# A four-layer graph network on one core: features turned by pairs of tiles, the norms' row by transposes, some half reciprocals on VectorE

### What is the reference?

```python
def layer0(h):   # alike in all: e = where(adj > 0, e, -big)
    Wh = h @ W
    e = leaky_relu((Wh @ a[:64])[:, :, None] + (Wh @ a[64:])[:, None, :], 0.2)
    y = elu(softmax(mask(e), -1) @ Wh + h @ W_res)
    return layernorm(y) * gamma + beta
def layer1(x):
    s = x @ W1 + b1
    e = leaky_relu((s @ a1 + ba1)[:, None, :] + (s @ a2 + ba2)[:, :, None], 0.01)
    return elu(softmax(mask(e), 1) @ s)
def layer2(x):   # four heads, averaged
    e = leaky_relu(q @ k.T / 8, 0.2)
    return leaky_relu(mean_over_heads(softmax(mask(e), -1) @ v), 0.2)
def layer3(x):   # n: norms of the rows
    return softmax(mask(beta * (x @ x.T) / (n @ n.T + bias)), 1) @ x
for layer in (layer0, layer1, layer2, layer3):
    x = layernorm(x + layer(x))
```

### What does the change do?

- Except for the cosine layer, two tiles of nodes are turned by one transpose of 128 columns: even tiles land in partitions 0 to 63, odd ones in 64 to 127, each once. There are 8 transposes in two units in place of 32 products with the identity in four. All that reads the turned features takes the columns in that even-odd order, the mask included, which is now written by two instructions in that order, and the head-bias products alternate between the halves and between two banks.
- The row of norms for the cosine stage is made by 16 transposes of a broadcast column. The diagonal matrix on VectorE and the product with ones go.
- In 5 of 32 cosine tiles (numbers 8, 13, 20, 25, 30) the second half of the reciprocal is made by VectorE: one scaling and four reciprocals of 256 columns, spread over four tiles.
- Layer 0's finish goes without ScalarE's relu: max(exp(min(x, 0)) - 1, x).
- In the first batch of layer 0, VectorE evicts three of four chunks of transposed probabilities, ScalarE one (two and two before).
- Slots of units and of finish steps are laid out anew; some units go to ScalarE; in the heads stage most units come behind the tile's transposes; one wait of the loads for the next pair goes with the diagonal.

```diff
-        UNITS = (12, 12, 9, 8)
-        STEPS = (31, 17, 17, 14)
+        UNITS = (10, 10, 7, 8)
+        STEPS = (30, 17, 17, 14)
...
+        def tile_at(c):
+
+            return c // 8 * 8 + c % 4 * 2 + c // 4 % 2
+
+        def spot(t):
+
+            return t // 8 * 8 + t % 2 * 4 + t % 8 // 2
+
+        def every_other(v, b):
+
+            return v.rearrange("p (g m u) d -> p g u m d", g=2, u=2)[:, b // 2, b % 2]
...
         FINISH_SLOTS = (
-            (0, 1, 1, 2, 2, 3, 4),
+            (0, 1, 1, 3, 3, 4, 5),
             (8, 9, 9, 10, 11, 12, 13, 14, 15, 16, 17, 19, 20, 21, 22),
-            (3, 3, 4, 4, 5, 6, 7, 8, 10, 12, 12, 14, 14, 15, 15),
+            (3, 3, 4, 4, 5, 8, 9, 10, 12, 14, 14, 16, 16, 17, 17),
             (5, 6, 6, 7, 8, 9, 10, 11, 12),
             (1, 2, 3, 4, 5, 6, 7, 8, 9),
             (6, 7, 8, 9, 10, 11, 12),
             (3, 4, 5, 8, 9, 9, 12),
-            (8, 9, 10, 11, 12, 13, 17),
+            (7, 8, 8, 11, 12, 13, 17),
         )
...
         UNIT_SLOTS = (
-            (11, 12, 13, 14, 18, 19, 20, 24, 25, 29, 30, 31),
-            (23, 23, 24, 24, 25, 25, 28, 28, 29, 29, 30, 30),
-            (17, 18, 19, 20, 22, 23, 24, 25, 26, 27, 29, 32),
-            (14, 15, 17, 18, 20, 21, 22, 23, 24),
-            (16, 18, 20, 22, 24, 50, 50, 52, 54),
-            (17, 19, 21, 23, 51, 53, 61, 62),
-            (11, 14, 15, 17, 19, 23, 26, 27),
-            (16, 17, 18, 19, 20, 21, 23, 24, 25, 28, 29, 30),
+            (13, 14, 16, 17, 18, 23, 24, 28, 29, 30),
+            (24, 24, 25, 25, 28, 28, 29, 29, 30, 30),
+            (19, 20, 22, 23, 24, 25, 26, 27, 29, 32),
+            (15, 18, 20, 21, 22, 23, 24),
+            (18, 22, 24, 50, 50, 52, 54),
+            (17, 18, 20, 22, 50, 52, 60, 61),
+            (11, 14, 15, 18, 20, 22, 25, 26),
+            (19, 20, 21, 22, 24, 25, 26, 29, 29, 30),
         )
-        UNITS_BY_ACT = ((0, 2, 4, 6), (0, 1, 2, 4, 6), (), (), (), (7,), (), ())
+        UNITS_BY_ACT = ((0, 2, 3, 4, 5), (0, 2, 4), (), (), (), (2, 7), (1,), ())
...
-            dve.tensor_scalar(mask[:, n // T, n % T, :].bitcast(U16), edge_slot(n).bitcast(U16), 257.0, -NO_EDGE,
-                              ALU.subtract, ALU.mult, saturate=False).then_inc(adj_used, 1)
+            into = mask[:, n // T, n % T, :].bitcast(U16).rearrange("p (g u m i) -> p g m u i", g=2, u=2, m=4)
+            pairs = edge_slot(n).bitcast(U16).rearrange("p (g m u i) -> p g m u i", g=2, m=4, u=2)
+            dve.tensor_scalar(into[:, 0], pairs[:, 0], 257.0, -NO_EDGE, ALU.subtract, ALU.mult, saturate=False)
+            dve.tensor_scalar(into[:, 1], pairs[:, 1], 257.0, -NO_EDGE, ALU.subtract, ALU.mult,
+                              saturate=False).then_inc(adj_used, 1)
...
-            if u < 4:
+            if u < (2, 2, 2, 4)[layer]:
...
                 for i in range(4):
+                    if layer != COSINE:
+                        t = 8 * u + 2 * i
+                        two = nodes[:, s, t:t + 2, :].rearrange("p t d -> p (t d)")
+                        mm = pe.transpose(ps[:, at + i * P:at + (i + 1) * P], two, ident[:])
+                        continue
                     for up in range(2):
                         mm = pe.matmul(ps[up * D:(up + 1) * D, at + i * P:at + (i + 1) * P], nodes[:, s, 4 * u + i, :],
                                        ident[:], start=True, stop=True)
...
+                c = (u - 2) % 4
+                rows, half = slice(c % 2 * D, (c % 2 + 1) * D), c // 2 * BANK
+                pe.wait_ge(*out_by_unit[k, c // 2])
+                if u < 6:
+                    mm = pe.matmul(ps[:, at:at + BANK], (wide0, wide1)[layer][rows, :],
+                                   feat_t[rows, s, half:half + BANK], start=True, stop=True)
+                else:
+                    weights = (w0_sb[rows, D:2 * D + 1], w1_sb[rows, 0:D + 1])[layer]
+                    for i in range(4):
+                        mm = pe.matmul(ps[:, at + i * P:at + i * P + D + 1],
+                                       feat_t[rows, s, half + i * P:half + (i + 1) * P], weights, start=True, stop=True)
+            elif layer == ATTEND and u == 2:
+                for q in range(2):
                     pe.wait_ge(*out_by_unit[k, q])
-                for t in range(T):
-                    mm = pe.matmul(ps[:, at + t * HEADS:at + (t + 1) * HEADS], feat_t[0:D, s, t * P:(t + 1) * P],
-                                   wv_sb[0:D, C:C + HEADS], start=True, stop=True)
+                for i in range(T // 2):
+                    for up in range(2):
+                        rows = slice(up * D, (up + 1) * D)
+                        to = (at, second)[up] + i * HEADS
+                        mm = pe.matmul(ps[:, to:to + HEADS], feat_t[rows, s, i * P:(i + 1) * P],
+                                       wv_sb[rows, C:C + HEADS], start=True, stop=True)
...
                 if u == 4:
-                    pe.wait_ge(diag_made, k // PAIR * 2 + s + 1)
-                mm = pe.matmul(ps[:, at:at + BANK], ones[:], diag[:, chunk], start=True, stop=True)
+                    pe.wait_ge(normed, k // PAIR * 2 + s + 1)
+                for i in range(4):
+                    t = 4 * (u - 4) + i
+                    mm = pe.transpose(ps[:, at + i * P:at + (i + 1) * P], norms[:, s, t:t + 1].to_broadcast([P, P]),
+                                      ident[:])
...
-
-        def diag_vector(dve, k):
-
-            dve.wait_ge(normed, k // PAIR * 2 + k % 2 + 1)
-            dve.tensor_tensor(diag.rearrange("p (t i) -> p t i", t=T), ident[:].unsqueeze(1).to_broadcast([P, T, P]),
-                              norms[:, k % 2, :].unsqueeze(2).to_broadcast([P, T, P]), ALU.mult).then_inc(diag_made, 1)
-
...
+                    dve.wait_ge(finished, at + 2)
+                    dve.scalar_tensor_tensor(tmp_a[:], tmp_a[:], -1.0, mixed[:, s], ALU.add, ALU.max).then_inc(finished, 1)
...
-                if f == 0:
-                    act.wait_ge(r_added, (k // PAIR * 2 * (1 + HEADS) + s + 1) * (T // FOLD))
-                    act.activation(tmp_b[:], mixed[:, s], ACT.Relu).then_inc(finished, 1)
-                elif f == 1:
...
         CHUNKS = {False: ((0, 4), (4, 4), (8, 4), (12, 4)), True: ((0, 4), (4, 4), (8, 4), (12, 4))}
-        BY_ACT = {False: (1, 3), True: (0,)}
...
-                2 * T * len(per_tile[False]) if heads else 0)
+        BY_ACT = {False: ((1,), (1, 3)), True: ((0,), (0,))}
+        BY_DVE = {False: ((0, 2, 3), (0, 2)), True: ((1, 2, 3), (1, 2, 3))}
...
                         rows = slice(up * D, (up + 1) * D)
-                        mm = pe.matmul(ps[:, S0 + col:S0 + col + BANK], query[rows, head % 2, t * P:(t + 1) * P],
-                                       feat_t[rows, s, col:col + BANK], start=True, stop=True)
+                        mm = pe.matmul(ps[:, S0 + col:S0 + col + BANK], query[rows, head % 2, spot(t) * P:(spot(t) + 1) * P],
+                                       feat_t[rows, s, hf * BANK:(hf + 1) * BANK], start=True, stop=True)
...
+                    r.side(side_tensor, pe, n, 1)
                 if n >= FOLD and n % FOLD == 3:
                     turn_back(n // FOLD - 1)
...
+        BEGUN = {8: 3, 13: 8, 20: 15, 25: 20, 30: 25}
+        ORDER = tuple(BEGUN)
+        PIECES = 4
+        inverse = folded_in[:, :]
         c_edges = sem("c_edges")
...
                     act.wait_ge(normed, r.q * 2 + s + 1)
-                act.activation(dst, query[:, s, :], ACT.Ln, bias=cos_cols[:, 1:2],
+                cols = slice(0, HALF if n in BEGUN else N)
+                act.activation(dst[:, cols], query[:, s, cols], ACT.Ln, bias=cos_cols[:, 1:2],
                                scale=norms[:, s, t:t + 1]).then_inc(c_ln, 1)
                 act.wait_ge(c_ln, r.l0 + n + 1)
-                act.activation(dst, dst, ACT.Exp, scale=-1.0).then_inc(c_recip, 1)
+                act.activation(dst[:, cols], dst[:, cols], ACT.Exp, scale=-1.0).then_inc(c_recip, 1)
 
...
                 at = r.bank(n, hf)
                 cols = slice(hf * HALF, (hf + 1) * HALF)
-                dve.tensor_tensor_reduce(probs_t[:, n % GROUP, cols], ps[:, at:at + HALF], r.recip(n)[:, cols],
+                factor = r.recip(n)[:, cols]
+                if hf == 1 and n in BEGUN:
+                    dve.wait_ge(c_inverse, (r.q * len(ORDER) + ORDER.index(n) + 1) * PIECES)
+                    factor = inverse
+                dve.tensor_tensor_reduce(probs_t[:, n % GROUP, cols], ps[:, at:at + HALF], factor,
...
+
+            def invert(n):
+
+                for i, m in enumerate(ORDER):
+                    s, t = m // T, m % T
+                    piece = n - BEGUN[m]
+                    if not 0 <= piece < PIECES:
+                        continue
+                    if piece == 0:
+                        if i > 0:
+                            dve.wait_ge(c_used, r.used(ORDER[i - 1], 1))
+                        else:
+                            dve.wait_ge(r_folded, r.rows_before // FOLD)
```

(93 more changed lines are left out.)

145 lines of the change are left out of this document (70 added, 75 removed).

### Where does the old version spend its time?

The page is one execution under the profiler, slowest core; times in us unless marked ns, Lnnn a source line. Parts: engine busy times, 40 slices in busy tenths (PEclk is TensorE's granted clock), DMA queues, the critical chain, the costliest instruction groups (busy, mean ns, idle before and its releaser), DMA issues. The chain is left out here.

```text
span 5409.7 us, 89943 instructions
## 1 busy us (share of the span) xinstructions
PE 5029.6 (93%) x36012; PEld 2985.2 (55%) x36012; DVE 4120.7 (76%) x7049; ACT 4605.9 (85%) x4883; POOL 92.8 (2%) x144
## 2 busy tenths in 40 slices
PE   6889999999879999999988999999997899999997
PEld 5546666654554665665455466665545546666543
DVE  5887778776788777877688877777768887777765
ACT  6888888889988788888998878888899887888888
POOL 0000000000000000000000000000000000000000
PEclk9999999999989999999998999999999999999999
DMA  5200000001410000000151000000015000000000
GB/s 55 23 1 1 1 1 1 1 1 16 48 16 1 1 1 1 1 1 1 16 53 11 1 1 1 1 1 1 1 18 56 7 1 1 1 1 1 1 1 9
DMA packets 55390, 48.50 MB, mean 9 GB/s; under 512 B 38208, under 2 KB 38592, under 8 KB 54976
## 3 DMA queue, kind: packets, MB, share of 16 engines
q0 software_dynamic: 18432, 33.56, 7.2%
q1 hardware_dynamic: 36544, 9.18, 0.8%
HBM read 139.20 MB, written 4.19 MB: 27 GB/s over the span
## 5 line engine op out<-in xcount | busy, mean ns | idle before, releaser
L1006 DVE COPY turned<-ps 128x512 f32<-128x512 f32 x1792 | 1138.4, 685 | 694.0 <-PE ps L777 692.7
L777 PEld LDWEIGHTS ps<-ident,probs 128*128 128x128 f32 x10240 | 1123.0, 143 | 621.3 <-issue 389.4
L777 PE MATMUL ps<-ident,probs 128*128 128x128 f32 x10240 | 1309.3, 282 | 137.5 <-ACT probs L890 125.6
L881 ACT ACTIVATE probs<-ps,head_bias 128x1024 f32<-128x1024 f32 x1024 | 1137.0, 1111 | 341.3 <-PE ps L751 331.4
L890 ACT ACTIVATE probs<-probs,lowest 128x2048 f32<-128x2048 f32 x640 | 1285.7, 2009 | 7.6 <-DVE lowest L984 7.4
L791 PE MATMUL ps<-turned,nodes 128*64 128x256 f32 x10240 | 1251.5, 387 | 2.5 <-ACT folded_in L911 2.5
L751 PE MATMUL ps<-feat_t,query 64*128 64x512 f32 x4096 | 1025.5, 615 | 3.5 <-DVE lowest L1280 2.1
L791 PEld LDWEIGHTS ps<-turned,nodes 128*64 128x64 f32 x10240 | 684.5, 137 | 392.6 <-issue 114.9
L994 DVE CUSTOM_DVE_ANT_0 probs<-probs,mask,lowest 128x1024 f32<-128x1024 f32 x512 | 657.7, 1285 | 75.4 <-DVE lowest L994 1.5
L994 DVE CUSTOM_DVE_ANT_0 probs<-probs,mask 128x1024 f32<-128x1024 f32 x512 | 622.6, 1216 | 5.3 <-ACT probs L881 5.3
L751 PEld LDWEIGHTS ps<-feat_t,query 64*128 64x128 f32 x4096 | 371.4, 188 | 437.3 <-issue 417.3
(11 more groups left out here) (145 smaller groups left out, 3839.1 us busy)
## 6 DMA issues: line engine op xcount, KB each, us to landing
adj_in<-in_adj POOLq DMA_DIRECT2D x128, 256.0 KB, 5.1
nodes<-in_x SPq DMA_DIRECT2D x8, 512.0 KB, 5.0
out<-tmp_a SPq DMA_DIRECT2D x8, 512.0 KB, 3.8
wv_sb<-in_wv SPq DMA_DIRECT2D x2, 64.0 KB, 2.2
probs<-in_wq_t SPq DMA_DIRECT2D x2, 64.0 KB, 2.3
probs<-in_wk_t SPq DMA_DIRECT2D x2, 64.0 KB, 2.5
probs<-in_bv SPq DMA_DIRECT2D x1, 128.0 KB, 3.2
w_sb<-in_w SPq DMA_DIRECT2D x2, 32.0 KB, 2.1
```

The lines of the kernel that those rows point to most:

```text
L777: mm = pe.transpose(ps[:, at + u * P:at + (u + 1) * P], probs[:, r.slot(n), j * P:(j + 1) * P], ident[:])
L881: act.activation(probs[:, r.slot(n), cols], ps[:, S0 + hf * HALF:S0 + (hf + 1) * HALF], ACT.Prelu, bias=head_bias[:, s, t, head:head + 1], ...
L1006: dve.tensor_copy(turned[:, p % 2, j0:j0 + size, (n % 2) * P:(n % 2 + 1) * P], ps[:, at:at + size * P].rearrange("p (a b) -> p a b", a=siz ...
```

### How long did it take before?

| what | before |
| --- | --- |
| median of three runs | 5,416.24 us |
| the profiled execution: time, span | 5,411.53 us, 5,409.7 us |
| busy: PE, ScalarE (ACT), VectorE (DVE) | 5,029.6, 4,605.9, 4,120.7 us |
| layer 0 stage of the second pair, 1,376 to 1,474 us: PE, DVE, ACT busy | 76.59, 79.31, 87.87 us of 98 |
| its second batch, 1,474 to 1,571 us | 82.28, 83.59, 86.77 us of 97 |
| heads stage of that pair, 1,722 to 2,110 us | 384.29, 294.42, 318.83 us of 388 |
| heads: from one exponential to the next, plain tile; with one turning unit | 5.73; 6.60 us |
| L1217, the exponential of the reciprocal, mean | 1,910 ns |
| L1020 and L1262, VectorE's reciprocal of 8 columns and of 1, mean | 198 and 156 ns |
| L902 and L1006, eviction of a 128x512 chunk by ScalarE and by VectorE, mean | 605 and 685 ns |

### What did the forecast say?

TensorE was taken to bound the heads stage, ScalarE the cosine stage, with ScalarE and VectorE nearly level in layer 0. Heads 13, cosine 6, layer 0 1 and line 2 make 22 us a pair, 88 in all: 5,330 us, range 5,288 to 5,378.

### What happened to the run time?

The edit saved 2.8% of the run time.

| what | before | after |
| --- | --- | --- |
| median on the same chip, four runs each | 5,416.11 us | 5,262.58 us |
| span of the profiled execution | 5,409.7 us | 5,261.2 us |
| ratio after to before | | 0.9716 (95%: 0.9704 to 0.9727) |

What follows compares the result with a forecast made beforehand.

Steps and rivals of the forecast that it cites:

- Layer 0: Layer 0: moved evacuation takes 9.7 us from ScalarE, gives VectorE 11; engines nearly level, so about 1 us a pair.
- The relu pass: Layer 0: its removal was counted only within that stage's gain of about 1 us a pair, with no size of its own.
- The norms' row: Heads stage: TensorE stands 3.21 us for VectorE's diagonal, ScalarE 6.26 us behind; new transposes wait for nobody, about 7 us.
- The head-bias products: Heads stage: two exponentials stand 6.7 us too far apart; alternating halves and banks halves the loss, about 4 us.
- the line stage: Line stage: fewer copies give 2 us a pair.
- Turning by pairs: Heads stage: turning a chunk costs 0.9 us each; two transposing units in place of four save about 2 us.
- The cosine stage: Cosine stage, ScalarE's: half reciprocals in five tiles save some 9 us, one more ScalarE unit takes 1.3; 6 us a pair.
- The way to slower: Layer 0 and cosine stage: VectorE becomes the limit, costing 20 us a pair, 5,436 us; chance of slower 0.06.

### Why was the prediction right in direction and too small in size?

The prediction said faster, by 86 us; the change gave 153.5 us. The main cause of the outcome is that TensorE no longer waits for VectorE's diagonal matrix: making the norms' row by transposes, alone in the kernel before, took the time from 5,414.0 to 5,366.3 us, 47.7 us. The other parts, each undone alone in the changed kernel, were worth: moving a chunk of layer 0's first batch from ScalarE to VectorE 27.1 us, half reciprocals on VectorE 24.3, alternating the head-bias products between the halves 21.0, no relu pass 18.0; the four undone together cost 88.9 us. Of the 65 us that the forecast missed, layer 0 has 38, the line stage 11, the cosine stage 6 and the heads stage 3, by the stages' lengths; the rest lies outside them.

Point by point, four pairs each:

- **Layer 0, forecast 4 us, measured 42.1 us by the stages' lengths. This is the step that failed**: it said that ScalarE and VectorE "were nearly level" there, so that moving a chunk's eviction from one to the other would give about 1 us a pair. They were not level. In the stage's first batch the windows before gave ScalarE 87.87 us and VectorE 79.31 of 98, and the forecast added up a move of 9.7 against 11 us over the whole batch, start-up stalls included. In its last twelve tiles ScalarE was full (62.42 of 62.68 us) and VectorE had a sixth of the time free (52.18). A tile's work moved off the full engine counts at once; the other's longer pass fills idle time. With two chunks each again in the changed kernel, the time rose by 27.1 us. VectorE's own relief (fewer evictions of side units) was left out of the comparison too. Of the rest of layer 0's 42.1 us, 9.3 are the relu's gap, and 7.3 a gap late in the second batch (7.4 us before, 5.6 now) that no run isolates.
- **The relu pass, forecast as nothing of its own, measured 18.0 us.** Its 1.06 us was the smaller part. ScalarE stood 13.3 us before its eight passes for VectorE's sum (1.66 us each), and everything in ScalarE's order behind it stood too. That wait was in the trace before. With the pass back, layer 0's second batch grew by 10.5 us over the pairs and the line stage's first, which holds the other four passes, by 3.0.
- **The norms' row, forecast 28 us, measured 47.7 us alone.** The wait in the heads stage was priced rightly per pair (7 us forecast, 27.1/4 = 6.8 measured), but partly by luck: the gap itself gave 5.4 us, and the other 1.4 came from three more units, where four transposes replace a product with ones. Part of the 5.4 us was the clock, granted at 0.50 behind the wait, where 8 score products took 3.16 us in place of 1.99. Left out was the second diagonal of each pair, in the cosine stage's first batch: a gap of 9.1 us where 5.9 is the pace, gone too (13.8 us over the pairs with the rest of that batch).
- **The head-bias products, forecast 16 us, measured 21.0 us for their order alone.** The forecast halved a loss of 6.7 us, which makes 3.4, and wrote 4. The heads stage's gap shrank by 4.9 us in three pairs and by 1.8 in the first, where the clock had not fallen, 16.5 us in all. Of this 1.4 us a pair is the order; most of the rest goes with a clock that had been granted at 0.50 during the unit and behind it. So the sum came out near the forecast, and not by halving the products alone. The same unit stands in the line stage, in a gap of 8.2 us (6.4 in the first pair) that is 3.9 us now. That was missed: the line stage was forecast at 8 us and gave 19.4. The Trainium skill, "TensorEngine Tiling (Array Packing)", Key Properties, says that different tiles of the array can execute weight loads and matmuls in parallel; by that rule, alternating the halves could halve the unit, and the traces agree in kind: 3.3 us with one half after the other, 1.95 us alternating. Under PSUM Pressure the same page of the Trainium skill says that different row tiles write to different PSUM banks; no run here tried one bank for both.
- **Turning by pairs, forecast 8 us.** Over the eight tiles that hold the turning units in the heads stage's first batch the time went from 51.6 to 49.2 us, 2.4 us a pair, as forecast. No run isolates it; with the slots and the mask it is in the 15 us that no part tested explains. Those 15 us hold a loss as well: with the four parts undone, layer 0's first batch took 372.6 us over the pairs, against 363.6 with the norms' row alone changed.
- **The cosine stage, forecast 24 us in all, gave 30.4 us; the half reciprocals alone measured 24.3 us.** The two 24s do not mean the same: the forecast took 1.3 us a pair off for a unit moved to ScalarE (its gap grew by 1.05 us), which the 24.3 leaves out, and of the stage's 30.4 us 12.8 are the diagonal's gap. VectorE took 7.8 us a tile (0.81 + 4 x 1.75) where 7 was forecast, and held: 78.30 of 86.52 us busy. A half saves 1.7 us, not 2, since 1,024 columns take 1.23 and 1.06 us where 2,048 take 2.08 and 1.91. The first of the five gains nothing: its gap is 0.5 us shorter, and two gaps before it, where VectorE's pieces fall among the previous batch's norm, are 0.6 us longer each.
- **The way to slower** (VectorE as the limit in layer 0 and in the cosine stage) did not happen. In layer 0's first batch VectorE is busy 57.30 of 59.80 us now, so this is where it would have begun.

The range was too narrow by the same fault: the forecast took stage averages as if engines near each other in busy time shared the load, and priced gaps one by one without listing all that stand out from the pace.

### What carries over to other kernels?

Where engines go through tiles in order, list the distance between one landmark instruction and the next for every tile and look at what stands out: here three quarters of the gain lay in ten gaps a pair, and the three that held a wait, with its releaser in the trace before, gave 43.7 us. Compare the engines' loads over steady tiles only; over a whole stage, stalls dilute the full engine and make the other look like its equal. Price a side pass by what its wait does to the in-order engine behind it (1.06 us of relu cost over 2 us a time), and place side work where nothing has to arrive for it.

### What did the runs show of the hardware?

- TensorE's granted clock can fall though the profile shows no idle time: 2.6 us into the 16 head-bias products of 4 columns (32 instructions, with TensorE busy end to end) it went to 0.50 and stood there from 1,880.4 to 1,887.2 us, and products that take 1.96 us took 3.76. Alternating between the halves the 16 products took 1.95 us in all and the clock stayed at 1.00. The Trainium skill, "TensorE: Matmul & The Clock Gate", Part 1, tells it as a gate that opens with the engine's activity and closes in idle times; the falls behind waits (next point) fit this, and the fall here came without one.
- It also fell behind waits: after 3.21 us without work for TensorE it was granted at 0.50 for 3.4 us, and 8 products that take 1.99 us took 3.16.
- The same instructions at the same place of the loop gave a gap of 9.29 us in one pair, with no fall of the clock, and 12.4 in the other three, so such a fall is not sure to come. With only the norms' row changed it was 10.98 us in all four, with 3.4 us at 0.50.
- VectorE's reciprocal takes 1,748 ns for 256 columns, 6.8 ns a column; a scaling of 1,024 columns takes 814 ns. One half reciprocal is 7.8 us on VectorE, against 1.7 us saved on ScalarE. Here it paid where VectorE had time to spare, and not in the tiles where it also had the previous batch's norm to finish.
